# Layer normalisation in a four-layer graph network: the inverse root as one power operation on Pool instead of log and exp on ACT with three refining steps on DVE

### Which function is being tuned?

```python
def _layernorm(x, axis=-1, eps=1e-05):
    m = jnp.mean(x, axis=axis, keepdims=True)
    v = jnp.var(x, axis=axis, keepdims=True)
    return (x - m) / jnp.sqrt(v + eps)

x = _layernorm(x + L0(x, edge_index, W, b))                 # two hops, then log_softmax(h @ W.T + b)
x = _layernorm(x + L1(x, W_self, W_neigh, b, src, dst))     # relu(x @ W_self + mean_neigh @ W_neigh + b)
x = _layernorm(x + L2(x, ...))                              # attention; a layernorm inside; two-layer MLP
x = _layernorm(x + L3(x, edge_index, edge_weight, ...))     # weighted segment sum of x @ weight
```

### What was edited?

The inverse root becomes one operation on Pool: (v + eps) to the power of -0.5, with the exponent from a constant tile. ACT's two operations and the three of the Newton step on DVE are gone; DVE's last one, the shift, stays and follows the root directly. The roots are called in Pool's rounds, with the lags that they had in ACT's. `sage` had no Pool work in its node pass and now has the roots.

```diff
+        minus_half = sb("minus_half", [P, J])
...
+            nc.gpsimd.memset(minus_half[:, :], -0.5)
...
-            return Count(sem(name + "_stats"), 4), Count(sem(name + "_roots"), 2), Count(sem(name + "_fixed"), 4), k
+            return Count(sem(name + "_stats"), 4), Count(sem(name + "_roots")), Count(sem(name + "_fixed")), k
...
-        def norm_roots(act, counts, g, s):
+        def norm_roots(pool, counts, g, s):
             stats, roots, fixed, k = counts
-            act.wait_ge(stats.sem, stats.at(g))
-            nc.scalar.activation(norm[:, k, 1, s, :], norm[:, k, 0, s, :], ACT.Ln).then_inc(roots.sem, 1)
-            act.wait_ge(roots.sem, roots.at(g, 1))
-            nc.scalar.activation(norm[:, k, 1, s, :], norm[:, k, 1, s, :], ACT.Exp,
-                                 scale=-0.5).then_inc(roots.sem, 1)
+            pool.wait_ge(stats.sem, stats.at(g))
+            nc.gpsimd.tensor_tensor(norm[:, k, 1, s, :], norm[:, k, 0, s, :], minus_half[:, :], ALU.pow
+                                    ).then_inc(roots.sem, 1)
 
         def norm_refine(dve, counts, g, s, k):
 
             v = nc.vector
             stats, roots, fixed, b = counts
-            var, y, w, off = (norm[:, b, q, s, :] for q in range(4))
             if k == 0:
                 dve.wait_ge(roots.sem, roots.at(g))
-                last = v.scalar_tensor_tensor(w, y, -0.5, y, ALU.mult, ALU.mult)
-            elif k == 1:
-                dve.wait_ge(fixed.sem, fixed.at(g, 1))
-                last = v.tensor_tensor(w, w, var, ALU.mult)
-            elif k == 2:
-                dve.wait_ge(fixed.sem, fixed.at(g, 2))
-                last = v.scalar_tensor_tensor(y, w, 1.5, y, ALU.add, ALU.mult)
-            else:
-                dve.wait_ge(fixed.sem, fixed.at(g, 3))
-                last = v.scalar_tensor_tensor(off, mv[:, b, s, :, 0], -1.0, y, ALU.mult, ALU.mult)
-            last.then_inc(fixed.sem, 1)
+                v.scalar_tensor_tensor(norm[:, b, 3, s, :], mv[:, b, s, :, 0], -1.0, norm[:, b, 1, s, :],
+                                       ALU.mult, ALU.mult).then_inc(fixed.sem, 1)
...
-            rounds(pool, NG, [(0, add)])
+            def roots(g, s, t):
+                norm_roots(pool, b_norm, g, s)
+            rounds(pool, NG, [(4, roots), (0, add)])
...
-            rounds(act, NG, [(6, result), (4, roots), (2, expo), (0, copy)])
+            rounds(act, NG, [(6, result), (2, expo), (0, copy)])
...
+        def sage_pool(pool):
+            def roots(g, s, t):
+                norm_roots(pool, c_norm, g, s)
+            rounds(pool, NG, [(2, roots)])
...
-            rounds(act, NG, [(6, xp_out), (4, copy2), (3, result), (2, roots), (0, copy)])
+            rounds(act, NG, [(6, xp_out), (4, copy2), (3, result), (0, copy)])
...
-            rounds(pool, NG, [(1, loop_rows)], RA)
+            def roots1(g, s, t):
+                norm_roots(pool, d_norm1, g, s % U)
+
+            def roots2(g, s, t):
+                norm_roots(pool, d_norm2, g, s % U)
+            rounds(pool, NG, [(7, roots2), (3, roots1), (1, loop_rows)], RA)
...
-            rounds(act, NG, [(4, normed), (8, result), (5, relu), (7, roots2), (3, roots1), (4, copy),
+            rounds(act, NG, [(4, normed), (8, result), (5, relu), (4, copy),
                              (0, power)], RA)
...
-            rounds(pool, NG, [(0, plus)])
+            def roots(g, s, t):
+                norm_roots(pool, e_norm, g, s)
+            rounds(pool, NG, [(2, roots), (0, plus)])
...
-            rounds(act, NG, [(0, copy), (2, roots), (4, result)])
+            rounds(act, NG, [(0, copy), (4, result)])
```

More of the change, by code:

```diff
@@ L1379, in result @@
                 norm_apply(act, b_norm, g, s, ring_o[:, s, :, :], ring_z[:, s, :, :], b_out)
-            def roots(g, s, t):
-                norm_roots(act, b_norm, g, s)
-            rounds(act, NG, [(6, result), (4, roots), (2, expo), (0, copy)])
+            rounds(act, NG, [(6, result), (2, expo), (0, copy)])
         c_mean = Count(sem("c_mean"))
@@ L1534, in xp_out @@
                 a.activation(flat(ring_b[:, s, :, :]), bank[PROJ[s % 2]][:, :], ACT.Copy).then_inc(c_xp.sem, 1)
-            def roots(g, s, t):
-                norm_roots(act, c_norm, g, s)
-            rounds(act, NG, [(6, xp_out), (4, copy2), (3, result), (2, roots), (0, copy)])
+            rounds(act, NG, [(6, xp_out), (4, copy2), (3, result), (0, copy)])
         d_own = Count(sem("d_own"), 4)
@@ L1866, in result @@
                 norm_apply(act, e_norm, g, s, ring_o[:, s, :, :], ring_z[:, s, :, :], e_out)
-            def roots(g, s, t):
-                norm_roots(act, e_norm, g, s)
-            rounds(act, NG, [(0, copy), (2, roots), (4, result)])
+            rounds(act, NG, [(0, copy), (4, result)])
         block = ctx.enter_context(nc.Block())
@@ L1894, in _ @@
                     sgc_pool(pool)
+                if run == 2:
+                    sage_pool(pool)
                 if run == 3:
```

### Where does the old version spend its time?

One profiled execution on the slowest core, in us unless ns is written; L12 is line 12 of the kernel. 1 busy time (PEld: TensorE's weight loads), 2 busy tenths in 40 slices (PEclk: granted clock), 3 DMA queues, 4 the chain that ended last, 5 costly groups with the idle time before them and its releaser, 6 DMA issues. The chain is left out here.

```text
span 10383.5 us, 176330 instructions
## 1 busy us (share of the span) xinstructions
PE 6297.8 (61%) x28306; PEld 4357.4 (42%) x28306; DVE 6321.8 (61%) x23764; ACT 4385.9 (42%) x12150; POOL 4630.5 (45%) x4982
## 2 busy tenths in 40 slices
PE   7757653320245655449999963664466666664577
PEld 3343431110013444129999953541244444431365
DVE  7897982224324998214444433333699999962498
ACT  7666631114323677224444420122344444422366
POOL 0160537770375233770000037437755555547644
PEclk8795985555556899559999975555688888875699
DMA  9500001129624787224444420012333333312488
GB/s 395 224 0 0 0 6 59 59 74 381 235 88 143 226 259 222 88 91 143 144 146 145 144 76 6 4 42 91 107 123 122 122 121 121 121 65 88 135 263 255
DMA packets 805674, 1333.25 MB, mean 128 GB/s; under 512 B 161654, under 2 KB 372971, under 8 KB 786676
## 3 DMA queue, kind: packets, MB, share of 16 engines
q1 hardware_dynamic: 690292, 1094.81, 31.6%
q0 software_dynamic: 115200, 236.78, 7.4%
HBM read 760.13 MB, written 601.58 MB: 131 GB/s over the span
## 5 line engine op out<-in xcount | busy, mean ns | idle before, releaser
L847 PE MATMUL bank<-got,near 128*128 128x256 f32 (+1 forms) x2000 | 1217.7, 713 | 2135.3 <-DVE near L820 840.9
L847 PEld LDWEIGHTS bank<-got,near 128*128 128x128 f32 x2000 | 500.9, 311 | 2850.7 <-issue 1465.1
L862 ACT ACTIVATE got<-bank 1x256 f32<-1x256 f32 (+1 forms) x995 | 373.4, 375 | 2242.0 <-DMA got<-x,from_at 782.9
L904 POOL DMA_INDIRECT a_got<-a,a_from x400 | 398.5, 996 | 1578.8 <-SPq L1120 1457.3
L835 DVE COPY to_at<-at 128x1 int32 (+1 forms) x1000 | 175.9, 176 | 1035.7 <-DMA sums<-done,to_at 704.9
L1176 ACT ACTIVATE ring_o<-ring_z,norm 128x256 f32<-128x256 f32 x1176 | 637.9, 590 | 197.6 <-DVE norm L1168 197.6
L792 POOL DMA_INDIRECT sums<-done,to_at x600 | 610.8, 1018 | 183.3 <-issue 174.5
L1194 PE MATMUL bank<-w_m,hid 128*128 128x256 f32 x1568 | 564.4, 523 | 188.6 <-ACT hid L1762 188.4
L1184 PE MATMUL bank<-ident,mix 128*128 128x128 f32 x2352 | 387.6, 290 | 451.6 <-ACT mix L1176 441.8
L1194 PE MATMUL bank<-w0t,feat 128*128 128x256 f32 x1568 | 422.9, 417 | 326.1 <-ACT feat L1362 325.1
L593 PE MATMUL bank<-hot_col,hot_row 128*128 128x196 bf16 (+1 forms) x4312 | 436.1, 250 | 298.9 <-DVE hot_row L426 298.9
(11 more groups left out here) (279 smaller groups left out, 19066.3 us busy)
## 6 DMA issues: line engine op xcount, KB each, us to landing
ring_s<-sums SPq DMA_DIRECT2D x588, 256.0 KB, 4.2
x<-ring_o SPq DMA_DIRECT2D x588, 256.0 KB, 3.3
ring_a<-x SPq DMA_DIRECT2D x588, 256.0 KB, 2.8
ring_a<-in_x_dram SPq DMA_DIRECT2D x390, 256.0 KB, 3.9
sums_gat<-zero_row SPq DMA_DIRECT2D x49, 1088.0 KB, 19.3
ring_s<-sums_gat SPq DMA_DIRECT2D x196, 272.0 KB, 2.6
sums<-zero_row SPq DMA_DIRECT2D x49, 1024.0 KB, 19.6
sums_src<-zero_row SPq DMA_DIRECT2D x49, 1024.0 KB, 19.6
```

What stands on the lines that cost most here:

```text
L847: nc.tensor.matmul(bank[s % 2][:, 0:w], near[:, s, :], got[:, s, 0:w], start=True, stop=True).then_inc(summed.sem, 1)
L862: nc.scalar.activation(got[0:1, s, 0:w], bank[(s - 1) % 2][0:1, 0:w], ACT.Copy).then_inc(carried.sem, 1)
L904: nc.gpsimd.indirect_dma_start(a_got[:, s, k, :], None, a16, bass.IndirectOffsetOnAxis(ap=a_from[:, s, k:k + 1], axis=0), bounds_check=N - ...
```

### What were the times without the change?

| | |
|---|---|
| median of 3 runs | 10349.25 us (10331.04 to 10365.34) |
| span of the profiled execution | 10383.5 us |
| PE busy | 6297.8 us (61%) |
| DVE busy | 6321.8 us (61%) |
| POOL busy | 4630.5 us (45%) |
| ACT busy | 4385.9 us (42%) |

### Did it help?

Slower: a run takes 6.3% more time than it did.

The kernel takes 11016.92 us (11001.36 to 11022.24), before 10341.89 us: ratio 1.063, 95% interval 1.0589 to 1.0671.

What follows compares the result with a forecast made beforehand. The prediction took a closed loop through DVE, Pool and TensorE to bound the first normalised stage, and a full DVE the attention stage. Sum: 760 - 295 - 45 = +420 us, so 10770 us, range 10550 to 11080.

Steps and rivals of the forecast that it cites:

- the three terms: Whole kernel: first normalised stage +760 us, attention stage -295 us, last stage -45 us, summing to +420 us.
- a ring: First normalised stage: each round becomes a closed loop through DVE, Pool and TensorE, 7.2 to 9.5 us, likeliest 8.3.
- The size of the ring: First normalised stage: a round goes from 4.43 to 8.3 us, over 196 groups +760 us.
- Four terms of the new round: First stage's loop: power operation 0.4 us, add 1.3, DVE 2.6 less 0.2, and up to 8.3 from 7.2 for idling TensorE.
- the hand-overs: First normalised stage: passing work between the engines of the loop takes 0.5 us of its 7.2 us.
- The attention pass: Attention stage, DVE full at 8.9 us a round: two refinement steps of 2.6 us go, 1.5 kept, -295 us.
- The last pass: Last stage: it loses the same DVE steps, -45 us.
- The pass between: Stage between attention and last: bound elsewhere, so 0 us.
- The way to the other side: First stage: overlooked slack keeps the loop open, DVE's relief gains 100 us, kernel about 9910 us; faster by over 0.3%: 0.08.

### Why was the prediction right, and where its sizes were off?

The forecast was 10770 us, slower by 420, in a range of 10550 to 11080; the kernel takes 11016.92. Direction and mechanism hold, and the three terms came out as follows.

**The main cause: an order on Pool that closes a ring.** The forecast said that in the first normalised pass Pool's add would stand behind the root of group g-4, so that DVE's statistics, Pool's root and add, TensorE's transposes and product, and DVE's next bias would follow one another within one round. That is what happens, and it alone makes the kernel slower: with Pool's two stages swapped and nothing else changed, the pass takes 733 us instead of 1810 and the kernel 9944.19 instead of 11016.92 us. In the kernel before, the bare wait for the statistics ahead of the add, without any power operation, took the pass from 827 to 1697 us.

**The size of the ring was too small: +760 forecast, +983 measured.** A round was put at 8.3 us and takes 9.28, and the round before was put at 4.43 us, from a part of the pass, where the whole pass gives 4.24. Four terms of the new round were low. The power operation was put at 0.4 us and takes 0.70 at the median on 128x2 elements. The add was put at 1.3 and takes 1.50, as it now starts while DVE's additions with two operands run (in one round the add starts at 4109.49, and they run from 4109.02 to 4109.90); before, it took 1.27. From DVE's 2.6 us between the bias and the end of the statistics 0.2 were taken off for steps that vanish, but the stretch still takes 2.57 (4106.18 to 4108.75). And 1.1 us were allowed for a TensorE that is slower after it idles; its lower clock costs 1.8, since with TensorE kept at work by unused multiplications the round falls from 9.28 to 7.46 us and the granted clock in the pass rises from 0.64 to 1.00. Together 0.3 + 0.2 + 0.2 + 0.7 = 1.4 us too little, of which about 0.4 comes back: at a granted clock of 1.00 the eight multiplications take 1.89 us and not 2.0, and start 0.49 us after the transposes and not 0.6; the other 0.2 is left, by difference, to the hand-overs, which were put at 0.5. At 1.00 of the clock the ring was forecast at 7.2 us and measures 7.46.

**The attention pass: -295 forecast, -306 measured.** The forecast took 1.5 of the 2.6 us per round that two refining steps of DVE lasted, blocked behind Pool's long additions, and said that part of the blocking would move. Both are seen. With the refining steps left out and the roots left on ACT the pass falls by 433 us, so the gain is DVE's. In the changed kernel the two power operations cost Pool 2 x 0.93 us a round, and Pool becomes the engine that sets the round, busy in 1048.88 of 1100 us and waiting for no other engine; that takes 127 us back. DVE's shift, which now follows the root directly, lasts 0.57 us on the mean, with Pool's operations beside it, and lasted 0.155 before; the wait has moved to what was left.

How two engines block each other is also in the Trainium skill, page "SBUF — State Buffer", section "Who interferes with whom": a VectorE instruction with two SBUF inputs contends with a GpSimd instruction that reads SBUF, the ports that they share are an exclusive lock, and the order of issue decides which of the two is blocked. The trace agrees on the blocking: in the run with the bare wait, DVE's two additions with two SBUF inputs took 1.95 us together beside Pool's add, where the same two took 0.88 in a round of the changed kernel, while the add took 1.26. On the order it is no proof: DVE, which was held up, is recorded as the first by 0.01 us.

```profile
4104.38 1.95 DVE L1324 SCALAR_TENSOR_TENSOR ring_z<-ring_b,soft,ring_a 128x256 f32<-128x256 f32 x2
4104.39 1.26 POOL L1290 TENSOR_TENSOR mix<-ring_a,ring_s 128x512 f32<-128x512 f32 x1 [7.64 <-DVE norm L1141]
```

**The last pass: -45 forecast, -37 measured. The pass between: 0 forecast;** its 196 groups take 1422 us before and after, and TensorE is busy in all of it (1300 of 1300 us, from 4700 to 6000 us before and from 5700 to 7000 after).

**The way to the other side** that the forecast named, slack that keeps the ring open, was put at 9910 us. With the add ahead of the root the ring is open and the kernel takes 9944.19 us; the first pass then takes 93 us less than before, where 100 were forecast. The change without the ring is worth 4% (ratio 0.9596); the place in Pool's order cost 1073 us and turned the sign. Taking the root on Pool is not what gains: with the three refining steps left out and the roots left on ACT the kernel took 9792.43 us, in one run, 152 less.

### What carries over to other kernels?

When work moves to another engine, take its wait along in thought: the engine hands that wait on to what stands behind it in its list. Here one wait ahead of Pool's add, with no work moved, made a pass 870 us longer. Write down what each moved wait now holds up and whether that leads back to the wait within the same round; if it does, the round is the sum of the ring and not its busiest engine, and swapping two stages may be worth more than the operations saved (here 1073 us). A ring that leaves TensorE idle may also lower its clock: here a round took 9.28 us at a granted clock of 0.64 and 7.46 at 1.00, so price TensorE's steps from rows at the lower clock too.

### What did the runs show of the hardware that was not expected?

- Pool's power operation on 128x2 fp32 takes 0.70 us at the median where an addition on 128x512 takes 1.27: it has 256 times fewer elements and takes a little over half the time. In the attention pass, beside a DVE that is busy in 1022.61 of 1100 us, it takes 0.93 on the mean.
- More work made the kernel faster: twelve multiplications per group whose results nothing reads took 349 us off, and TensorE's granted clock in that pass went from 0.64 to 1.00. The four transposes of the ring went from 1.12 to 0.65 us.
